# A decoder layer's self-attention: the row of maxima copied by ScalarE, GpSimd's division later and in place, four buffers for GpSimd's head

### What is the reference?

```python
def _L0_attn_ref(x, Wq, Wk, Wv, Wo_w, Wo_b, span_w, span_b):
    ...
    scores = jnp.einsum('bhtd,bhsd->bhts', q, k) / SCALE
    scores = jnp.where(causal[None, None], scores, NEG_INF)
    attn = jax.nn.softmax(scores, axis=-1)
    mask = jnp.clip((R + z[:, :, None, None] - dist) / R, 0.0, 1.0)
    attn = attn * mask
    attn = attn / (attn.sum(axis=-1, keepdims=True) + 1e-08)
    out = jnp.einsum('bhts,bhsd->bhtd', attn, v)
```

### What does the change do?

ScalarE instead of VectorE copies the transposed row of maxima from PSUM to `mrow`, between the two pairs of exponentials of the step in which it is transposed, and issues its DMA behind the second pair. VectorE's inversion comes five steps behind a row's end instead of four, GpSimd's division nine steps instead of six, and it writes into `num` itself, from where the row is stored; `ao` is gone. The weighed heads have separate buffers: two for VectorE's three heads, four for GpSimd's one. GpSimd's weighing then waits for the products of four steps before instead of two.

```diff
@@ -58,10 +58,11 @@
 
 KB = T // P
 SCALE = float(DH) ** -0.5
-SLOTS_E, SLOTS_EM = 5, 2
+SLOTS_E, SLOTS_DVE, SLOTS_POOL = 5, 2, 4
 E_KEPT = 3
 SBANKS = 2
 POOL_HEADS = 1
+INVERTED, DIVIDED = 5, 9
 DEN_EPS = 1e-8
 
 
@@ -510,13 +511,13 @@
         mm = sb("B_mm", [P, ROWS], F32R)
         mrow = sb("B_mrow", [ROWS, P], F32R)
         e = sb("B_e", [P, SLOTS_E, HPG, BLK], F32)
-        em = sb("B_em", [P, SLOTS_EM, HPG, BLK], F32)
+        em_dve = sb("B_em_dve", [P, SLOTS_DVE, HPG - POOL_HEADS, BLK], F32)
+        em_pool = sb("B_em_pool", [P, SLOTS_POOL, POOL_HEADS, BLK], F32)
         num = sb("B_num", [P, 2, BLK], F32)
         den = sb("B_den", [P, BLK], F32)
         inv = sb("B_inv", [P, BLK], F32)
         packed = sb("B_packed", [P, PACK], F32)
         packed_inv = sb("B_packed_inv", [P, PACK], F32)
-        ao = sb("B_ao", [P, BLK], F32)
         pM = ps("B_pM", [P, HPG, BLK], F32)
         pS = ps("B_pS", [P, SBANKS, BLK], F32)
         pN = ps("B_pN", [P, BLK], F32)
@@ -602,8 +603,8 @@
                     events += [(g0 + NT * c + 27 - STEPS + EARLY, "high", it + 1, c) for c in range(BPB)]
                     events.append((g0 + STEPS, "near", it + 1, 0))
                 events += [(g0 + ENDS[qb] + 2.5, "pack", it, qb) for qb in range(BPB) if it * BPB + qb < LAST_ROW]
-                events += [(g0 + ENDS[qb] + 4.5, "spread", it, qb) for qb in range(BPB) if it * BPB + qb < LAST_ROW]
-                events += [(g0 + ENDS[qb] + 6.5, "out", it, qb) for qb in range(BPB)]
+                events += [(g0 + ENDS[qb] + INVERTED + 0.5, "spread", it, qb) for qb in range(BPB) if it * BPB + qb < LAST_ROW]
+                events += [(g0 + ENDS[qb] + DIVIDED + 0.5, "out", it, qb) for qb in range(BPB)]
             events.sort()
             for f, kind, g, c in events:
                 row = g * BPB + c
@@ -640,7 +641,7 @@
                         sp.dma_start(inv[h * DH:(h + 1) * DH, :], inv_sc[row % 2, h].partition_broadcast(DH)).then_inc(inv_loaded, 16)
                 else:
                     sp.wait_ge(out_ready, row + 1)
-                    sp.dma_start(a_rows[row_of(g, c)], ao[:, :]).then_inc(stored, 16)
+                    sp.dma_start(a_rows[row_of(g, c)], num[:, row % 2, :]).then_inc(stored, 16)
             sp.wait_ge(stored, 16 * ITS * BPB)
             sp.wait_ge(inv_stored, 16 * LAST_ROW)
             sp.wait_ge(inv_loaded, 64 * LAST_ROW)
@@ -664,7 +665,7 @@
 
             then(pool.memset(ks[3 * DH:ROWS_S, 0, :, :].bitcast(F32), 1.0))
             pool.sem_inc(const_ready, 1)
-            disti = em[:, :, :, :].rearrange("p s h n -> p (s h n)")[:, 0:T].bitcast(I32)
+            disti = em_dve[:, :, :, :].rearrange("p s h n -> p (s h n)")[:, 0:T].bitcast(I32)
             then(pool.iota(disti, pattern=[[1, T]], base=0, channel_multiplier=-1))
             then(pool.tensor_scalar(ndist[:, :], disti, -1.0 / RAMP, 0.0, ALU.mult, ALU.add))
             pool.sem_inc(const_ready, 1)
@@ -690,8 +691,8 @@
                 if (qb, kb) == (1, 1):
                     pool.wait_ge(near_copied, 16 * (f // STEPS + 1))
                 pool.wait_ge(exp_ready, HPG * f + POOL_HEADS)
-                at_least(pool, mixed, f + 1 - SLOTS_EM)
-                nc.gpsimd.tensor_tensor(em[:, f % SLOTS_EM, mine, w0:], e[:, f % SLOTS_E, mine, w0:],
+                at_least(pool, mixed, f + 1 - SLOTS_POOL)
+                nc.gpsimd.tensor_tensor(em_pool[:, f % SLOTS_POOL, :, w0:], e[:, f % SLOTS_E, mine, w0:],
                                         mask_of(f, mine), ALU.mult).then_inc(masked_pool, 1)
 
             def add_pair(a):
@@ -707,8 +708,7 @@
                 else:
                     pool.wait_ge(inverse, row + 2)
                 pool.wait_ge(num_out, row + 1)
-                at_least(pool, stored, 16 * row)
-                nc.gpsimd.tensor_tensor(ao[:, :], num[:, row % 2, :], inv[:, :], ALU.mult).then_inc(out_ready, 1)
+                nc.gpsimd.tensor_tensor(num[:, row % 2, :], num[:, row % 2, :], inv[:, :], ALU.mult).then_inc(out_ready, 1)
 
             for f in range(2):
                 weigh(f)
@@ -717,10 +717,9 @@
                     weigh(f)
                 if (f - 1) % STEPS in PAIRS:
                     add_pair(f - 1)
-                if f >= 6 and (f - 6) % STEPS in ENDS:
-                    divide(row_at(f - 6))
-            for row in range(row_at(ITS * STEPS - 5), LAST_ROW + 1):
-                divide(row)
+                if f >= DIVIDED and (f - DIVIDED) % STEPS in ENDS:
+                    divide(row_at(f - DIVIDED))
+            divide(LAST_ROW)
 
         @block.vector
         def _(dve):
@@ -739,8 +738,8 @@
                 if (qb, kb) == (1, 1):
                     dve.wait_ge(near_copied, 16 * (f // STEPS + 1))
                 dve.wait_ge(exp_ready, HPG * (f + 1))
-                at_least(dve, mixed, f + 1 - SLOTS_EM)
-                nc.vector.scalar_tensor_tensor(em[:, f % SLOTS_EM, mine, w0:], mask_of(f, mine), 1.0,
+                at_least(dve, mixed, f + 1 - SLOTS_DVE)
+                nc.vector.scalar_tensor_tensor(em_dve[:, f % SLOTS_DVE, :, w0:], mask_of(f, mine), 1.0,
                                                e[:, f % SLOTS_E, mine, w0:], ALU.min, ALU.mult).then_inc(masked_dve, 1)
 
             def reduce_unit(u):
@@ -750,13 +749,9 @@
                 nc.vector.tensor_reduce(mx[:, :, qt, c], pM[:, :, 0:w], AX.X, ALU.max).then_inc(max_taken, 1)
                 if u % STEPS in ENDS:
                     dve.wait_ge(max_taken, u + 1)
+                    dve.wait_ge(turned, row_at(u))
                     nc.vector.tensor_reduce(mm[:, :].rearrange("p (h q) -> p h q", h=HPG), mx[:, :, :, 0:qb + 1],
                                             AX.X, ALU.max, negate=True).then_inc(neg_ready, 1)
-
-            def take_turned(row):
-                dve.wait_ge(turned, row + 1)
-                at_least(dve, mrow_loaded, 16 * row)
-                nc.vector.tensor_copy(mrow[:, :], pM[0:ROWS, 0, 0:P]).then_inc(mrow_ready, 1)
 
             def invert(row):
                 dve.wait_ge(den_packed, 64 * (row + 1))
@@ -771,10 +766,8 @@
 
             dve.sem_inc(max_taken, EARLY)
             dve.sem_inc(neg_ready, EARLY_ROWS)
-            take_turned(0)
             dve.wait_ge(spans_loaded, 16)
             take_spans(0)
-            take_turned(1)
             for f in range(2):
                 weigh(f)
             for f in range(2, ITS * STEPS + 2):
@@ -782,14 +775,12 @@
                 g = f // STEPS + 1
                 if f % STEPS == 28 and g < ITS:
                     take_spans(g)
-                if (u - 1) % STEPS in ENDS and u <= ITS * STEPS:
-                    take_turned(row_at(u - 1))
                 if u < ITS * STEPS:
                     reduce_unit(u)
                 if f < ITS * STEPS:
                     weigh(f)
-                if f >= 4 and (f - 4) % STEPS in ENDS:
-                    invert(row_at(f - 4))
+                if f >= INVERTED and (f - INVERTED) % STEPS in ENDS:
+                    invert(row_at(f - INVERTED))
             for half in range(2):
                 invert_last(half)
 
@@ -804,6 +795,11 @@
                     nc.scalar.activation(e[:, f % SLOTS_E, h, w0:], pS[:, h % SBANKS, w0:],
                                          ACT.Exp, scale=SCALE).then_inc(exp_ready, 1)
 
+            def take_turned(row):
+                act.wait_ge(turned, row + 1)
+                at_least(act, mrow_loaded, 16 * row)
+                nc.scalar.activation(mrow[:, :], pM[0:ROWS, 0, 0:P], ACT.Copy).then_inc(mrow_ready, 1)
+
             def row_out(row):
                 act.wait_ge(mrow_ready, row + 1)
                 act.dma_start(qs[3 * DH:3 * DH + 1, row % BPB, :, :].bitcast(F32), mrow[:, :].bitcast(F32)).then_inc(mrow_loaded, 16)
@@ -815,7 +811,7 @@
 
             def take_num(row):
                 act.wait_ge(mixed, end_of(row) + 1)
-                at_least(act, out_ready, row - 1)
+                at_least(act, stored, 16 * (row - 1))
                 nc.scalar.activation(num[:, row % 2, :], pN[:, :], ACT.Copy).then_inc(num_out, 1)
 
             def ramp(g, c, h):
@@ -831,8 +827,9 @@
                 nc.scalar.activation(mask[:, h, t] if c else mask_row0[:, h, :], ndist[:, t],
                                      ACT.Relu, bias=span[:, h:h + 1], scale=1.0).then_inc(ramped[c], 1)
 
-            row_out(0)
-            row_out(1)
+            for row in range(EARLY_ROWS):
+                take_turned(row)
+                row_out(row)
             act.wait_ge(const_ready, 2)
             for h in range(HPG):
                 ramp(0, 0, h)
@@ -845,11 +842,14 @@
                     exps(f, (0, 1))
                 if (f - 2) % STEPS in ENDS:
                     take_den(row_at(f - 2))
-                u = f - 1 + STEPS - EARLY
-                if (u - 1) % STEPS in ENDS and EARLY < u <= ITS * STEPS:
-                    row_out(row_at(u - 1))
+                u = f + STEPS - EARLY
```

(11 more changed lines are left out.)

### What did one profiled run look like?

The page is one execution under the profiler, slowest core; times in us unless marked ns, Lnnn a source line. Parts: engine busy times, 40 slices in busy tenths (PEclk is TensorE's granted clock), DMA queues, the critical chain, the costliest instruction groups (busy, mean ns, idle before and its releaser), DMA issues. The chain is left out here.

```text
span 3282.8 us, 49291 instructions
## 1 busy us (share of the span) xinstructions
PE 2934.6 (89%) x18474; PEld 1649.8 (50%) x18474; DVE 1784.8 (54%) x2008; ACT 1124.4 (34%) x2638; POOL 874.1 (27%) x730
## 2 busy tenths in 40 slices
PE   8998799999998999999998789999999787777778
PEld 6876333333333334333333678888888342332345
DVE  4355577778786878777783345555554510000038
ACT  3222444445454545444454223333333100110123
POOL 0000544444453444444353022222221000000013
PEclk9999799999999999999999799999999888878889
DMA  4553766565766565565744411112211769999954
GB/s 167 179 202 131 179 134 148 127 153 128 158 141 132 137 147 140 128 142 121 155 97 84 157 36 65 64 64 67 68 66 65 261 248 420 420 421 420 421 220 160
DMA packets 215608, 555.84 MB, mean 169 GB/s; under 512 B 31534, under 2 KB 65992, under 8 KB 178585
## 3 DMA queue, kind: packets, MB, share of 16 engines
q1 hardware_dynamic: 194649, 442.24, 38.9%
q0 software_dynamic: 13824, 100.67, 15.5%
q10 hardware_dynamic: 6976, 10.75, 0.9%
HBM read 359.87 MB, written 84.14 MB: 135 GB/s over the span
## 5 line engine op out<-in xcount | busy, mean ns | idle before, releaser
L804 ACT ACTIVATE B_e<-B_pS 128x512 f32<-128x512 f32 (+3 forms) x1280 | 614.1, 533 | 752.3 <-PE B_pS L899 430.1
L750 DVE TENSOR_REDUCE mx<-B_pM 128x4 f32<-128x2048 f32 (+2 forms) x299 | 592.1, 1980 | 311.9 <-PE B_pM L885 219.5
L694 POOL TENSOR_TENSOR B_em<-B_e,B_mask 128x512 f32<-128x512 f32 (+3 forms) x288 | 435.0, 1512 | 587.1 <-PE B_pN L938 579.5
L899 PE MATMUL B_pS<-B_qs,B_ks 97*128 97x512 f32 (+3 forms) x1280 | 503.4, 447 | 20.8 <-DMA B_qs<-q_hi 10.3
L743 DVE SCALAR_TENSOR_TENSOR B_em<-B_mask,B_e 128x1536 f32<-128x1536 f32 (+3 forms) x288 | 471.3, 1637 | 54.4 <-ACT B_e L804 52.5
L899 PEld LDWEIGHTS B_pS<-B_qs,B_ks 97*128 97x128 f32 x1280 | 226.9, 193 | 346.8 <-issue 224.9
L931 PE MATMUL B_pD<-B_em,B_ones 128*32 128x512 f32 (+3 forms) x2560 | 317.7, 569 | 18.0 <-POOL B_em L694 9.8
L938 PE MATMUL B_pN<-B_em,B_v 128*32 128x512 f32 (+3 forms) x2560 | 307.7, 552 | 0.0
L2125 PE MATMUL E_pI<-ring,hT 128*32 128x512 f32 x1024 | 184.3, 813 | 101.9 <-DMA ring<-in_L_ffn_e_W_dram 57.8
L2048 DVE TENSOR_TENSOR E_ug<-E_pT,bT 128x32 f32 x32 | 5.7, 192 | 446.5 <-PE E_pT L2135 446.5
L924 PE MATMUL B_pD<-B_e,B_tiny 128*32 128x512 f32 (+3 forms) x1792 | 203.8, 538 | 27.4 <-DMA B_e<-B_e 27.4
(11 more groups left out here) (294 smaller groups left out, 4696.5 us busy)
## 6 DMA issues: line engine op xcount, KB each, us to landing
ring<-in_L_ffn_e_W_dram SPq DMA_DIRECT2D x128, 1024.0 KB, 21.8
B_e<-B_e POOLq DMA_DIRECT2D x96, 1024.0 KB, 7.7
ring<-in_L_ffn_e_Wg_dram SPq DMA_DIRECT2D x64, 1024.0 KB, 23.6
B_ks<-k_hi SPq DMA_DIRECT2D x64, 256.0 KB, 3.9
B_qs<-q_hi SPq DMA_DIRECT2D x64, 256.0 KB, 4.5
E_xq<-xT_sc ACTq DMA_DIRECT2D x18, 512.0 KB, 10.2
ring<-x_sc SPq DMA_DIRECT2D x36, 256.0 KB, 2.7
qc<-in_x_dram SPq DMA_DIRECT2D x34, 256.0 KB, 2.7
```

Of the source, the lines that this page charges most:

```text
L694: nc.gpsimd.tensor_tensor(em[:, f % SLOTS_EM, mine, w0:], e[:, f % SLOTS_E, mine, w0:], mask_of(f, mine), ALU.mult).then_inc(masked_pool, 1)
L750: nc.vector.tensor_reduce(mx[:, :, qt, c], pM[:, :, 0:w], AX.X, ALU.max).then_inc(max_taken, 1)
L804: nc.scalar.activation(e[:, f % SLOTS_E, h, w0:], pS[:, h % SBANKS, w0:], ACT.Exp, scale=SCALE).then_inc(exp_ready, 1)
L899: last = nc.tensor.matmul(pS[:, h % SBANKS, w0:], ks[0:ROWS_S, kb // NT, h, kb % NT * P:(kb % NT + 1) * P], qs[0:ROWS_S, qb, h, w0:], star ...
```

### How fast was the old version?

| | |
|---|---|
| median time of 3 runs | 3279.68 us (3276.38 to 3284.31) |
| the profiled execution's own time | 3284.68 us |
| its span | 3282.8 us |
| TensorE (PE) busy in the span | 2934.6 us, 89% |
| VectorE (DVE) busy | 1784.8 us, 54% |
| ScalarE (ACT) busy | 1124.4 us, 34% |
| GpSimd (POOL) busy | 874.1 us, 27% |
| from 500 to 700 us: PE, DVE, ACT, POOL busy | 186.4, 150.7, 95.2, 84.8 us of 200 |
| from 1100 to 1300 us: PE, DVE, ACT, POOL busy | 188.2, 157.7, 99.2, 91.6 us of 200 |
| PE from 900 to 1100, 1300 to 1500 and 1500 to 1700 us | 181.1, 182.2, 185.3 us of 200 |
| granted clock of TensorE in the 200 us windows from 500 to 1700 us | 0.96, 0.98, 0.95, 0.98, 0.97, 0.94 |
| one score product (L899), mean | 0.447 us |
| one copy of a row of maxima (L759), x32, median | 0.272 us |
| TensorE idle before it transposes the maxima (L868) | 14.7 us |
| one weighing on GpSimd (L694) at 1019.29 us | 1.27 us |

### What was predicted before the run?

TensorE was taken to bound self-attention, so only its idle time counted: 36 + 9 + 13 = 58 us, less about 5 us for ScalarE's copies and a little for returning waits, gives 51 us: 3229 us, range 3204 to 3260.

### Faster or slower?

Faster: a run takes 2.7% less time than it did.

| | before | after |
|---|---|---|
| median | 3281.41 us (4 runs, 3276.38 to 3284.31) | 3192.03 us (4 runs, 3187.11 to 3195.24) |
| ratio to before | | 0.9728 (95% interval 0.9708 to 0.9747) |
| span of the profiled execution | 3282.8 us | 3187.9 us |
| TensorE busy | 2934.6 us | 2896.6 us |
| VectorE busy | 1784.8 us | 1853.1 us |

The kernel became 2.7% faster, 89 us, against 51 us forecast. The first reading: TensorE has the same 18474 matmuls in both, yet its busy time fell by 38.0 us. Its time outside them fell by 56.9 us (348.2 to 291.3 us, span less busy time).

What follows compares the result with a forecast made beforehand.

Steps and rivals of the forecast that it cites:

- TensorE bounds the stage: Self-attention: TensorE is busy 0.91 to 0.94 from 500 to 1700 us, so only its idle time can be won.
- The copy on ScalarE: Before the product behind the transposed row of maxima: some 36 of TensorE's 42.7 us idle time go.
- the 27.4 us that TensorE waits before the summed pairs: TensorE's wait before summed pairs: about half goes, 13 us; the sum still needs all exponentials of its second step.
- the 9.8 us that TensorE waited for GpSimd's head: TensorE's wait for the head GpSimd weighs: goes almost entirely, 9 us.
- The three steps of delay: GpSimd's division: three steps later, some 12 us, cover its longest wait for the inverse, 8.2 us.
- The delay and the four buffers: GpSimd runs ahead and no longer waits for the inverse: together 9 us before its head and 13 before summed pairs.
- The wait before the transposition: TensorE's wait for the maxima themselves, 14.7 us, stays.
- ScalarE's copies ahead of the second pair of exponentials: On ScalarE, between the two pairs of exponentials: a cost of about 5 us against the gain.
- waits that return: On TensorE: a little of the gain comes back as waits for VectorE.
- The strongest way to slower: Earlier GpSimd weighing slows VectorE by over 0.25 us in each of 320 steps, bounding the step: 3310 us; slower 0.05.
- VectorE's weighing stays at 1.75 us: VectorE's weighing keeps 1.75 us beside GpSimd's, while GpSimd's takes 2.41 us instead of 1.27 alone.

### Why the time fell by 89 us and the prediction said 51 us

The main cause of the 89 us is that the change closed gaps in TensorE's work in self-attention, 57 us of waits, and that with these gaps closed its clock stayed at 2.4 GHz nearly throughout, which gave some 40 us more: the busy time of the same 18474 matmuls fell by 38.0 us. About half of the whole is the copy's move to ScalarE (46 us alone), the other half the later division or the four buffers, either of which is nearly enough. All eight profiles fit, by two sums for each kernel: TensorE's four waits (for the copied maxima, the transposition, the summed pairs and the weighed heads), and half of the time at the lower clock in self-attention (374 to 1704 us of the span).

| kernel | four waits, us | lower clock, us | waits + half of it + extra products | less than before | span less than before |
|---|---|---|---|---|---|
| before | 102.8 | 102.4 | 154.0 | | |
| after | 45.8 | 17.1 | 54.4 | 99.6 | 94.9 |
| the change, but VectorE copies | 75.5 | 88.7 | 119.9 | 34.1 | 35.3 |
| before, with only the copy moved to ScalarE | 73.0 | 61.4 | 103.7 | 50.3 | 53.3 |
| the change, but two buffers for GpSimd's head | 49.8 | 27.3 | 63.5 | 90.5 | 91.1 |
| the change, but inversion and division as early as before | 53.8 | 34.1 | 70.9 | 83.1 | 83.7 |
| the change without the four buffers and without the delay | 75.4 | 68.3 | 109.6 | 44.4 | 40.4 |
| the change, but VectorE copies and useless products (43.4 us) fill the gap | 40.1 | 10.2 | 88.6 | 65.4 | 71.7 |

The last two columns agree within 7 us in each row. Of the change's gain, 57 us are waits and 43 us are clock by this sum, which is 5 us above the gain of the span and 10 above that of the medians.

- The forecast said that TensorE bounds the stage and that only its idle time can be won. This step failed; it put the gain from the clock at nothing. The forecast read the granted clock of 0.94 to 0.98 as a condition, not as a loss that the gaps themselves cause. The records have 102.4 us at half clock before and 17.1 us after. With VectorE's copy put back and the gap before it filled with useless products, the copy as late as ever, the time fell from 3242.7 to 3212.4 us and the lower clock from 88.7 to 10.2 us.
- The copy on ScalarE was forecast to give 36 of 42.7 us of idle time; 40.6 us went. The copy moved alone gave 46 us (3284.5 to 3238.9 us), clock included. The reason given held: VectorE's copy stood behind its weighing. In that kernel the clock still fell 16 times. The largest idle time in the 10 us ahead of a fall was the wait for a summed pair 8 times, the wait before the transposition 5 times and the wait for VectorE's weighed heads 3 times; that is read from its trace, and closing these waits one by one was not tried.
- Of the 27.4 us that TensorE waits before the summed pairs, 13 were to go, and 17.0 went. 9 of the 9.8 us that TensorE waited for GpSimd's head were to go, and 6.3 went (3.5 us remain). The three steps of delay did cover the wait for the inverse, 87.6 to 0.6 us.
- The delay and the four buffers were summed as one gain, which was right: with both taken back the kernel took 3244.5 us, with only the buffers taken back 3202.2, with only the delay taken back 3200.2. Either one alone brings over 40 us, the second 5 to 7 us more, which is within the noise. That either one lets GpSimd issue its work in time is argued from its order of work, not shown: with two buffers and the late division it waits 593.6 us for buffers, with four buffers and the early division up to 8.3 us at a time for the inverse, and neither costs more than 7 us.
- The wait before the transposition was to stay at 14.7 us and is 21.1 us. It is 14.7 us with two buffers and also with the early division; only the kernels with both the four buffers and the later division have 21.1 us. Why VectorE is late there was not followed up.
- 5 us were set aside for ScalarE's copies ahead of the second pair of exponentials, and 2 us for waits that return. The sum of the four waits fell by 57.0 us, near the 58 us forecast ahead of these deductions. Of the deductions only the 6.4 us before the transposition show.
- The strongest way to slower was that VectorE slows by over 0.25 us in each step and then bounds it. It slowed by more: three full heads take 2.22 us instead of 1.87 (500 to 1700 us). The forecast had taken from one pair of rows that VectorE's weighing stays at 1.75 us beside GpSimd's; but already before the change 43 of them began while GpSimd worked, and the 34 of these with no second instruction of GpSimd's beside them took 2.38 us at the median. It did not bound the step. In the windows with TensorE at full clock VectorE is busy up to 179 us of 200, and the products' wait for it before the weighed heads is 7.8 us against 8.1 before. The price of that way was wrong because it gave VectorE no room: VectorE had stood idle for 311.9 us before its 299 reductions of scores, 219.5 us of them for TensorE, and is idle there for 150.9 us now.

### What carries over to other kernels?

A granted clock under 1.0 in a stretch where TensorE is the bound is a loss to be forecast like a wait. Find what the engine did just ahead of each fall, and add half of the time at the lower clock to what closing that gap may bring; here it added some 40 us to 57 us of waits. Where two parts of a change cure the same wait, price them once: the later division and the four buffers were each worth over 40 us without the other, and 5 to 7 us with it. In an in-order engine, a 0.27 us copy costs what stands ahead of it; give it to the engine that is free when the data comes.

### What did the runs show of the hardware?

Useless work can make a kernel faster: with VectorE copying, eight extra products at each of 29 row ends, 43.4 us of TensorE's time, brought 30 us (3242.7 to 3212.4 us), as the lower clock fell from 88.7 to 10.2 us. Moving the copy instead is better still (3192 us).

VectorE's weighing (two inputs from SBUF) and GpSimd's multiplications hardly overlap. The timeline of the kernel after:

```profile
887.33 1.28 POOL L695 TENSOR_TENSOR B_em_pool<-B_e,B_mask 128x512 f32<-128x512 f32 x1 [1.31 <-ACT B_e L795]
...
887.43 2.79 DVE L742 SCALAR_TENSOR_TENSOR B_em_dve<-B_mask,B_e 128x1536 f32<-128x1536 f32 x1
...
891.64 1.57 POOL L695 TENSOR_TENSOR B_em_pool<-B_e,B_mask 128x512 f32<-128x512 f32 x1
...
891.99 4.07 DVE L742 SCALAR_TENSOR_TENSOR B_em_dve<-B_mask,B_e 128x1536 f32<-128x1536 f32 x1
...
892.88 1.55 POOL L711 TENSOR_TENSOR B_num<-B_num,B_inv 128x512 f32<-128x512 f32 x1
```

VectorE's instruction at 887.43 us ends at 890.22, 1.61 us after GpSimd's ends at 888.61. The one at 891.99 us ends at 896.06, 1.63 us after GpSimd's second instruction (892.88 + 1.55 = 894.43 us). Its own time is 1.75 us where nothing else runs. So all but the last 1.6 us of it waits for GpSimd to end, and for both of GpSimd's instructions if two follow each other. In this trace, from 500 to 1700 us, all 105 weighings of three full heads that began beside one running instruction of GpSimd's ended 1.61 to 1.66 us behind it, and of 20 with a second one 18 ended as long behind the second. The reverse was seen in the kernel before, where VectorE began first, took its 1.75 us, and GpSimd's instruction beside it took 2.41 us instead of 1.27. GpSimd was ahead at 43 of these weighings before, at 34 with two buffers, and at 125 with four. The Trainium skill, page "SBUF — State Buffer", section "Who interferes with whom", says that a VectorE instruction with two SBUF inputs contends with a GpSimd instruction that reads SBUF, and that issue order decides who blocks. These rows agree.
